# Norms, routing and scatters of the second expert layer inside the last two batches of the second attention

## The chip, the cores and the metric

One core of one Trainium2 chip runs the whole program in one launch. The metric is the device time of an execution in microseconds (us), lower is better, as a median over runs. The kernel is written by hand for the five engines: TensorE (PE, matmuls; PEld is its loading of the stationary operand), VectorE (DVE), ScalarE (ACT), GpSimd (POOL) and SyncE (SP, which here issues DMAs). Each engine runs its own list of instructions in order and waits on semaphores for the others.

## What is computed

Four layers work on x of 8 batches of 256 tokens with 128 numbers each, 2048 tokens in all: a first attention, a first expert layer with two experts a token, a second attention of 16 heads over 256 tokens and 256 context rows a batch, and a second expert layer. The last one is the subject here:

```python
def _L1_ffn_ref(x, Wr, W1, W2):            # x: layernorm of the second attention's result
    E = 8; cap = 2048 // 8                 # 8 experts, 256 rows each
    probs = softmax(xf @ Wr)
    eidx = argmax(probs); p_tok = probs[eidx]
    onehot = one_hot(eidx, E)
    rank = (cumsum(onehot, axis=0) - onehot)[eidx]   # tokens before it, same expert
    keep = rank < cap                                # later ones are dropped
    xe = the kept rows, laid at expert * cap + rank
    ye = relu(xe @ W1[e]) @ W2[e] * p_tok
    y = ye scattered back to the tokens; x + y is the result
```

The rank of a token depends on all tokens before it, not on those behind it.

## The kernel before

Tokens lie in 16 tiles of 128, two tiles a batch. The second attention works through 8 batches of 8 pairs of heads. The Python function `over_batches(eng, step, first, last)` (line 364) writes a batch's steps for one engine: the first three batches are written out, the middle ones are a loop on the chip, and the last one (batch 7) is written out again, followed by a call with `new` false that finishes what lags by one pair. Each of the five engines has its own `step(b, new, old, more)`. Within a step, `p` is the pair of heads and `t` the half of 128 query rows.

For one pair TensorE makes scores (line 1588), the next pair's keys, queries and values in three passes each (lines 1553 to 1555), turns the weights (128x128 transposes, line 1337, the helper of all transposes), multiplies them by the values (line 1641) and by the output matrix (line 1650). VectorE takes the maximum of each row (line 1021) and the reciprocal of each sum (line 998), ScalarE the exponential (line 1281), POOL scales the weights by the reciprocal (line 605), and VectorE and ScalarE copy the turned weights (lines 1028 and 1291). TensorE waits for POOL's scaling before it turns, by `p1_ready`. Once a batch, in the fourth pair of the next one, VectorE adds the attention's result to x (line 1013, semaphore `x3_ready`).

The bank of PSUM for keys, `KB` (bank 4), is free between the copy of a pair's keys and the next pair's keys. Batches 1 and 2 already use it: norms of context tiles are spread over their pairs, and in batch 2 four tiles at a time are turned through `KB`.

After all batches the second expert layer starts. VectorE norms four groups of four tiles (`normalise(16, ...)`, lines 646 to 661), with squares on ScalarE (line 1139) and the power -0.5 on POOL (line 499). TensorE turns the groups, ScalarE copies them to `xmT`, TensorE makes logits of 16 tiles (line 1671), VectorE does softmax, top value and index (lines 1062 to 1080), TensorE makes ranks within a tile and totals of a tile (lines 1675 and 1676), VectorE sums the totals over tiles in four doubling steps and works out each token's slot (lines 1085 to 1109). POOL then scatters 16 tiles of normed rows to DRAM by slot, one indirect DMA a tile:

```python
            inverse_roots(16, 4)
            pool.memset(yg, 0.0).then_inc(yg_zero, 1)
            pool.wait_ge(slots_ready, 1)
            pool.wait_ge(ln_done, 20)
            pool.wait_ge(zeroed, 64)
            for t in range(NT):
```

SP loads the experts' weights at `x3_ready`, waits for all 16 scatters, and gathers all expert rows in one DMA. TensorE turns them (line 1337) and works through 8 experts (lines 1701 and 1692); results go to DRAM and are gathered back by POOL (line 627). Unused slots: index E1*CAP and above is dropped by the scatter.

## Time and profile before

| | |
|---|---|
| median of 3 runs | 1220.44 us (1219.79 to 1225.65) |
| the profiled execution | 1219.08 us, of which the trace spans 1217.0 us |
| busy: PE, PEld | 1019.5 us (84%), 708.0 us (58%) |
| busy: DVE, ACT, POOL | 812.5 us (67%), 641.8 us (53%), 518.5 us (43%) |
| mean granted clock of TensorE | 0.918 |
| chain that ended last | PE 62%, DVE 11%, issue 8%, POOL 8%, SP's queue 4%, DMA 3%, ACT 2% |

Busy time is a share of the whole span. The stages differ: an engine that is nearly full in one stage can be idle in the next, so the stages have to be read apart, by windows and by the timeline. The granted clock is a share of TensorE's full 2.4 GHz; 0.50 is its half level. "issue" in a chain is time in which an engine waited for nothing that the profile shows. Two rows of MATMUL in a trace make one float32 matmul with a small right side, so counts of them are twice those of the code.

### The profile page before, as it was taken

The page shows a single profiled execution, that of the slowest core. Times are in us where ns is not written, and L with a number is a line of the kernel's source. Part 1 is how long each engine was busy: PE and PEld are TensorE (multiplying, and loading weights), DVE is VectorE, ACT ScalarE, POOL GpSimd, SP SyncE. Part 2 cuts the span into 40 slices and gives each one's busy share as a digit, 9 for nine tenths or more (in the row PEclk, how much of TensorE's full clock was granted, in tenths as well). Part 3 has the DMA queues.
Part 4 walks back from the last instruction along what each step waited for, and adds up shares of the span by engine and source line. Part 5 has one row for each costly group of instructions (what it writes and reads, how often), then busy time and mean ns, then how long its engine had stood idle before and what let it go on. Part 6 is the DMA issues. An engine that isn't in the chain of part 4 may idle for free.

```text
span 1217.0 us, 24294 instructions
## 1 busy us (share of the span) xinstructions
PE 1019.5 (84%) x7368; PEld 708.0 (58%) x7368; DVE 812.5 (67%) x2554; ACT 641.8 (53%) x1490; POOL 518.5 (43%) x786
## 2 busy tenths in 40 slices
PE   1475799999999598996999999999999999974190
PEld 1253566666566376774666666666666666643180
DVE  2664799999899354486788867776777667755011
ACT  0343567677767343445666666666666666641020
POOL 3332567667579604413543323333333333322405
PEclk9578799999999799998999999999999999995595
DMA  5258655556544203410000000000000000004212
GB/s 164 72 147 284 187 160 164 168 154 180 151 145 135 68 21 106 130 32 16 19 12 1 1 1 1 1 1 0 0 0 0 0 0 1 1 18 122 66 35 66
DMA packets 88249, 86.14 MB, mean 71 GB/s; under 512 B 9266, under 2 KB 79542, under 8 KB 87664
## 3 DMA queue, kind: packets, MB, share of 16 engines
q1 hardware_dynamic: 84352, 77.64, 21.7%
q0 software_dynamic: 3824, 7.58, 2.2%
q8 instruction: 40, 0.66, 0.2%
q14 instruction: 33, 0.27, 0.1%
HBM read 56.00 MB, written 12.58 MB: 56 GB/s over the span
## 4 chain that ended last, share of the span: by engine, by line
PE 62%; DVE 11%; issue 8%; POOL 8%; SPq 4%; DMA 3%; ACT 2%; POOLq 0%; DVEq 0%; ACTq 0%
PE bank L1337 11%; PE bank L1641 8%; PE bank L1588 8%; PE turned L1337 6%; PE bank L1553 4%; DVE late L843 3%; PE bank L1371 3%; PE bank L1536 3%; PE bank L1554 3%; PE bank L1555 3%; PE bank L1510 2%; PE bank L1409 2%; PE bank L1511 2%; PE bank L1650 2%; SPq L391 2%
## 5 line engine op out<-in xcount | busy, mean ns | idle before, releaser
L605 POOL TENSOR_SCALAR work<-work,small 128x512 f32<-128x512 f32 x256 | 174.1, 692 | 334.7 <-DVE small L998 334.6
L1337 PE MATMUL bank<-const,work 128*128 128x128 f32 (+1 forms) x1232 | 173.9, 281 | 63.4 <-DMA work<-xe_scratch 32.6
L1281 ACT ACTIVATE work<-bank,small 128x512 f32<-128x512 f32 x256 | 174.5, 686 | 85.6 <-DVE small L1021 85.6
L1021 DVE TENSOR_REDUCE small<-bank 128x1 f32<-128x512 f32 x256 | 164.7, 685 | 78.8 <-PE bank L1588 78.8
L843 DVE CUSTOM_DVE_ANT_0 late<-bank,work 128x256 f32<-128x256 f32 x512 | 186.0, 418 | 40.3 <-DMA work<-in_mask 20.9
L1337 PEld LDWEIGHTS bank<-const,work 128*128 128x128 f32 (+1 forms) x1232 | 145.5, 144 | 91.8 <-DMA work<-xe_scratch 32.9
L549 POOL TENSOR_SCALAR late<-late,small 128x256 f32<-128x256 f32 x256 | 121.2, 483 | 105.4 <-DVE small L843 104.0
L1337 PE MATMUL turned<-const,late 128*128 128x128 f32 x1024 | 145.0, 284 | 9.2 <-ACT late L1181 6.2
L1181 ACT ACTIVATE late<-turned 128x512 f32<-128x512 f32 x256 | 138.4, 591 | 26.1 <-PE turned L1337 24.4
L1337 PEld LDWEIGHTS turned<-const,late 128*128 128x128 f32 x1024 | 112.2, 143 | 30.2 <-issue 5.7
L1588 PE MATMUL bank<-keys,high 64*128 64x512 f32 x768 | 124.0, 428 | 5.6 <-ACT work L1281 4.8
L1641 PE MATMUL bank<-pt,late 128*64 128x256 f32 x1024 | 124.6, 385 | 0.0
L1173 ACT ACTIVATE late<-late,small 128x256 f32<-128x256 f32 x128 | 65.1, 509 | 89.6 <-DVE small L843 89.1
L1028 DVE COPY pt<-bank 128x512 f32<-128x512 f32 x128 | 87.9, 686 | 36.4 <-PE bank L1337 36.4
L1588 PEld LDWEIGHTS bank<-keys,high 64*128 64x128 f32 x768 | 62.5, 185 | 55.3 <-issue 22.8
L1409 PE MATMUL bank<-qk 32*128 32x256 f32 x512 | 65.5, 335 | 29.7 <-DVE small L843 19.1
L1641 PEld LDWEIGHTS bank<-pt,late 128*64 128x64 f32 x1024 | 67.8, 136 | 38.5 <-issue 10.8
L1371 PE MATMUL bank<-late,vz 128*32 128x256 f32 x1024 | 82.5, 395 | 0.2 <-ACT late L1181 0.2
L1409 PEld LDWEIGHTS bank<-qk 32*128 32x128 f32 x512 | 39.1, 189 | 72.8 <-DVE small L843 45.4
L1291 ACT ACTIVATE pt<-bank 128x512 f32<-128x512 f32 x128 | 77.2, 603 | 1.4 <-PE bank L1337 1.4
L516 POOL TENSOR_TENSOR small<-small 128x4 f32<-128x4 f32 (+1 forms) x48 | 60.2, 1256 | 23.7 <-DVE small L723 23.7
L1244 ACT ACTIVATE high<-bank 128x256 fp32r<-128x256 f32 x64 | 24.5, 384 | 78.0 <-PE bank L1555 78.0
(226 smaller groups left out, 1695.8 us busy)
## 6 DMA issues: line engine op xcount, KB each, us to landing
work<-in_mask SPq DMA_DIRECT2D x128, 256.0 KB, 3.7
qk<-high SPq DMA_DIRECT2D x128, 64.0 KB
qk<-planes SPq DMA_DIRECT2D x128, 64.0 KB
xs_scratch<-zeros SPq DMA_DIRECT2D x12, 256.0 KB, 3.3
late<-xs_scratch SPq DMA_DIRECT2D x12, 256.0 KB, 5.1
ys_scratch<-work SPq DMA_DIRECT2D x12, 256.0 KB, 2.3
ffnw<-in_W SPq DMA_DIRECT2D x2, 1024.0 KB, 7.2
ffnw<-in_W SPq DMA_DIRECT2D x8, 256.0 KB, 7.0
```

What stands on the lines that cost most here:

```text
L549: pool.tensor_scalar(zs[:, v % 4, 0, t, :], zs[:, v % 4, 0, t, :], -1.0, rowmax[:, v % 4, t:t + 1], ALU.mult, ALU.add).then_inc(shifted_po ...
L605: pool.tensor_scalar(P1[:, n, t, :], P1[:, n, t, :], rc1[:, n, t:t + 1], 1.0, ALU.mult, ALU.mult).then_inc(p1_ready, 1)
L843: dve.tensor_tensor_reduce(zs[:, h % 4, s, t, :], SC[2 * (h % 2) + s][:, t * S:(t + 1) * S], masks[:, (h // 2) % 4, h % 2, t, :], 1.0, LOW ...
L1021: dve.tensor_reduce(nm1[:, 2 * (p % 2) + r, t:t + 1], SA[r][:, :], X, ALU.max, negate=True).then_inc(nm1_ready, 1)
L1028: dve.tensor_copy(PT[:, 2 * (pair[1] % 2) + t, 2:4, :], TU[1][:, :].rearrange("p (t q) -> p t q", t=2)).then_inc(pt1_dve, 1)
L1181: act.activation(weights[:, v % 4, s].rearrange("p k q -> p (k q)"), turned[:, 2 * s * S:2 * (s + 1) * S], ACT.Exp, scale=-1.0).then_inc(e ...
L1281: act.activation(P1[:, n, t, :], SA[r][:, :], ACT.Exp, bias=nm1[:, n, t:t + 1], accum_out=sum1[:, n, t:t + 1]).then_inc(exp1_done, 1)
L1337: return pe.transpose(dst, src, ident)
L1371: i = mm(PO[32 * j:32 * j + 32, (g % 2) * S:(g % 2 + 1) * S], VZ[:, kt, 4 * g + 2 * v + u, :], weights[:, 2 * u + v, s, kt, :], start=(u = ...
L1409: i = mm(SC[2 * (h % 2) + s][:, t * S:(t + 1) * S], qk[rows, sl, t * P:(t + 1) * P], qk[rows, sl, S:2 * S], start=True, stop=True)
L1588: i = mm(SA[r][:, :], q[rows, rot, t * P:(t + 1) * P], k[rows, rot, :], start=(n == 0), stop=(n == 2))
L1641: i = mm(OB[DH1 * r:DH1 * (r + 1), 0:S], V1[:, kt, 2 * v + r, :], PT[:, 2 * (v % 2) + r, kt, :], start=(kt == 0), stop=(kt == 3))
```

## The change

Second expert layer, set 0 is the first twelve tiles (`EARLY` = 12), set 1 the last four.

- Norms of groups 0 to 2 (tiles 0 to 11) stand in batch 6: centring in pairs 0, 3, 5, variance in pairs 1, 4, 6, rescaling in pairs 2, 5, 7. They are turned through `KB` in pairs 4 and 6 of batch 6 and pair 0 of batch 7, and ScalarE copies them from there.
- In batch 7: logits of set 0 in pair 2, softmax and top value in pair 3, index in pair 4, marks in pair 5, ranks and slots in pair 6, the first four scatters in pair 7, eight more right behind POOL's last scaling.
- Ranks are made by TensorE over tiles: the matmul with `before` and one with ones for each distance are added in the same bank, `logit_bank`. A thirteenth, zeroed tile gives the totals of set 0, kept in `sent` for set 1. The doubling steps on VectorE are gone.
- Behind the attention stand group 3 and set 1 alone, then four scatters.
- Batch 6 is written out instead of looped (`last` = 2).
- `xn_tok` moves from `work` to `late`, `yg` from `late` to `work`; the clearing of `yg` waits for the last turned weights.

```diff
+EARLY = NT - 4
...
-        xn_tok = work[:, 0:2048].rearrange("p (t d) -> p t d", t=NT)
+        xn_tok = late[:, 4096:6144].rearrange("p (t d) -> p t d", t=NT)
...
-        yg = late[:, 4096:6144].rearrange("p (t d) -> p t d", t=NT)
+        yg = work[:, 0:2048].rearrange("p (t d) -> p t d", t=NT)
...
+        logit_bank = [w.rearrange("p (t e) -> p t e", e=E1) for w in (banks[4][:, 0:(EARLY + 1) * E1], banks[4][:, 0:4 * E1])]
...
+                        if is_batch(b, B - 2) and t == 1 and p in (1, 4, 6):
+                            inverse_roots({1: 16, 4: 17, 6: 18}[p], 1)
+                        if is_batch(b, B - 1) and p == 7:
+                            if t == 0:
+                                pool.wait_ge(slots_ready, 1)
+                                pool.wait_ge(zeroed, 64)
+                            send(2 * t, 2)
+            over_batches(pool, step, 3, 2)
+            send(4, EARLY - 4)
+            inverse_roots(19, 1)
+            pool.wait_ge(p1_turned, 4 * PAIRS * B)
             pool.memset(yg, 0.0).then_inc(yg_zero, 1)
...
+            pool.wait_ge(slots_ready, 2)
+            send(EARLY, 4)
...
+                        if is_batch(b, B - 2) and t == 1:
+                            if p in (0, 3, 5):
+                                centre({0: 16, 3: 17, 5: 18}[p])
+                            if p in (1, 4, 6):
+                                deviate({1: 16, 4: 17, 6: 18}[p])
+                            if p in (2, 5, 7):
+                                rescale({2: 16, 5: 17, 7: 18}[p])
+                        if is_batch(b, B - 1):
+                            if (p, t) == (2, 1):
+                                shift_logits(0)
+                            if (p, t) == (3, 1):
+                                find_top(0)
+                            if (p, t) == (4, 1):
+                                find_index(0)
+                            if (p, t) == (5, 1):
+                                mark_top(0)
+                            if (p, t) == (6, 1):
+                                number_slots(0)
+            over_batches(dve, step, 3, 2)
             dve.wait_ge(x3_ready, B)
-
-            normalise(16, [(x[:, g, :], xn_tok[:, g, :]) for g in four])
...
+            centre(19)
+            deviate(19)
+            rescale(19)
+            shift_logits(1)
+            find_top(1)
+            find_index(1)
+            mark_top(1)
+            number_slots(1)
...
+            def rank_slots(s):
+
+                pe.wait_ge(oh_ready, s + 1)
+                n, first = (EARLY + 1, 0) if s == 0 else (4, EARLY)
+                mm(logit_bank[s][:, 0:n], before, oneh[:, first:first + n], start=True, stop=False)
+                for d in range(1, n):
+                    i = mm(logit_bank[s][:, d:n], ones[:, :], oneh[:, first:first + n - d], start=False, stop=(d == n - 1))
+                i.then_inc(rank_made, 1)
```

The order on POOL at the end of the second attention, before (line 605 scales weights, 499 is the power of a norm, 616 clears `yg`, 622 scatters):

```order
L605 TENSOR_SCALAR work<-work,small 128x512 [waits rc1_ready]
L605 TENSOR_SCALAR work<-work,small 128x512
L499 TENSOR_TENSOR small<-small 128x4 [waits ln_var] x4
L616 MEMSET late 128x2048
L622 DMA xe_scratch<-work,slot_i 2048x128 [waits zeroed,ln_done,slots_ready]
```

And of the change (615 scales, 503 is the power, 635 clears, 604 scatters):

```order
L615 TENSOR_SCALAR work<-work,small 128x512 [waits rc1_ready]
L615 TENSOR_SCALAR work<-work,small 128x512
L604 DMA xe_scratch<-late,slot_i 2048x128 [waits zeroed,slots_ready]
L604 DMA xe_scratch<-late,slot_i 2048x128
L615 TENSOR_SCALAR work<-work,small 128x512 [waits rc1_ready]
L615 TENSOR_SCALAR work<-work,small 128x512
L604 DMA xe_scratch<-late,slot_i 2048x128 x10
L503 TENSOR_TENSOR small<-small 128x4 [waits ln_var]
L635 MEMSET work 128x2048 [waits p1_turned]
L604 DMA xe_scratch<-late,slot_i 2048x128 [waits slots_ready]
L604 DMA xe_scratch<-late,slot_i 2048x128 x3
```

Two scatters stand between the last two scalings, ten behind them and ahead of the one power that is left; four follow the clearing.

VectorE in batch 7, from pair 6 to pair 7, before (1028 copies turned weights, 998 is the reciprocal of the sums, 1021 the row maximum):

```order
L1028 COPY pt<-bank 128x512 [waits p1_turned]
L998 RECIPROCAL small<-small 128x2 [waits exp1_done]
L1021 TENSOR_REDUCE small<-bank 128x1 [waits s1_made0]
L1021 TENSOR_REDUCE small<-bank 128x1 [waits s1_made1]
```

And of the change (1107 copies, 1061 to 1077 are `number_slots(0)`, 1013 is the reciprocal, 1100 the maximum):

```order
L1107 COPY pt<-bank 128x512 [waits p1_turned]
L1061 COPY small<-bank 128x8 [waits rank_made]
L1062 COPY sums<-bank 128x96
L1067 TENSOR_TENSOR sums<-sums,oneh 128x96 [waits slot_rank,dve_own]
L1069 TENSOR_REDUCE routing<-sums 128x12 [waits dve_own]
L1070 TENSOR_SCALAR routing<-routing 128x12
L1072 TENSOR_TENSOR routing<-routing 128x12 [waits dve_own]
L1073 TENSOR_SCALAR routing<-routing 128x12
L1075 TENSOR_TENSOR routing<-routing 128x12 [waits dve_own]
L1077 CAST slot_i<-routing 128x12 [waits dve_own]
L1013 RECIPROCAL small<-small 128x2 [waits exp1_done]
L1100 TENSOR_REDUCE small<-bank 128x1 [waits s1_made0]
```

The nine slot steps, the first of which waits for the ranks of TensorE, stand ahead of the reciprocal and the maxima.

ScalarE in batch 6, pair 6, of the change (1307 copies queries, 1344 is the exponential, 1354 copies turned weights, 1280 copies turned normed rows, 1303 takes the high parts of the next batch's keys):

```order
L1307 ACTIVATE high<-bank 128x256 [waits q1_made]
L1344 ACTIVATE work,small<-bank,small 128x512 [waits nm1_ready] x2
L1354 ACTIVATE pt<-bank 128x512 [waits p1_turned]
L1280 ACTIVATE xmT<-bank 128x512 [waits d_turned]
L1303 ACTIVATE keys<-xcT 128x256 [waits q1_made]
L1303 ACTIVATE keys<-xnT 128x256
```

The copy of normed rows stands ahead of the high parts, and waits for TensorE's transposes of them; before, nothing stood between the row that is 1354 here and the high parts.

## Rows read from the trace of the kernel before

**Rows 1.** Windows: span; PE, PEld, DVE, ACT, POOL busy (count); clock, DMA share, GB/s.
```profile
1076.00:1092.00 16.00, 12.85 (x92) 7.74 (x90) 5.32 (x11) 6.59 (x16) 2.72 (x4) 1.00 0.00 1
1092.00:1096.00 4.00, 0.00 (x0) 0.00 (x0) 3.79 (x10) 1.26 (x2) 0.00 (x0) 0.68 0.51 194
1096.00:1108.00 12.00, 6.70 (x29) 5.62 (x30) 7.83 (x17) 3.53 (x6) 6.54 (x5) 0.50 1.02 287
1108.00:1152.00 44.00, 5.48 (x24) 5.09 (x24) 8.98 (x73) 0.31 (x1) 15.70 (x16) 0.50 0.15 46
```

**Rows 2.** Timeline behind the second attention: start, duration, engine, line, operation.
```profile
1091.59 0.42 DVE L1013 TENSOR_TENSOR x<-bank,x 128x256 f32<-128x256 f32 x1 [6.39 <-PE bank L1337]
...
1093.70 0.63 ACT L1139 ACTIVATE late<-work 128x512 f32<-128x512 f32 x1 [2.65 <-DVE work L650]
...
1096.09 1.02 POOL L499 TENSOR_TENSOR small<-small 128x4 f32<-128x4 f32 x1 [13.56 <-DVE small L656]
...
1098.41 1.38 POOL L499 TENSOR_TENSOR small<-small 128x4 f32<-128x4 f32 x1 [1.30 <-DVE small L656]
...
1102.75 0.72 DVE L661 TENSOR_TENSOR work<-work,small 128x512 f32<-128x512 f32 x1
...
1103.53 2.11 PE L1337 MATMUL bank<-const,work 128*128 128x128 f32 x8 [0.51 <-DVE work L661]
...
1105.43 6.83 PE L1671 MATMUL bank<-small,xmT 128*128 128x8 f32 x32
```

**Rows 3.** Chain that ended last, in the routing of the second expert layer.
```profile
1114.23 1.20 DVE routing L1073 x16
...
1115.45 2.29 DVE idx L1076 x17
...
1119.57 0.30 DVE sums L1085
...
1123.45 0.18 DVE slot_i L1109
```

**Rows 4.** Timeline: first and last scatter, the gather, and TensorE's restart.
```profile
1124.45 1.11 POOL L622 DMA_INDIRECT xe_scratch<-work,slot_i  x1 [18.96 <-DVE slot_i L1109]
...
1143.75 0.97 POOL L622 DMA_INDIRECT xe_scratch<-work,slot_i  x1 [0.30 <-issue]
...
1145.97 0.72 SPq L391 DMA_DIRECT2D work<-xe_scratch  x1
...
1152.18 1.11 PE L1337 MATMUL bank<-const,work 128*128 128x128 f32 x4 [32.65 <-DMA work<-xe_scratch]
```

**Rows 5.** Timeline of VectorE: line 1013, once a batch of the second attention.
```profile
658.02 0.42 DVE L1013 TENSOR_TENSOR x<-bank,x 128x256 f32<-128x256 f32 x1 [0.66 <-PE bank L1337]
...
725.64 0.42 DVE L1013 TENSOR_TENSOR x<-bank,x 128x256 f32<-128x256 f32 x1 [1.46 <-PE bank L1337]
...
790.35 0.42 DVE L1013 TENSOR_TENSOR x<-bank,x 128x256 f32 x1 [1.60 <-PE bank L1337]
...
855.50 0.42 DVE L1013 TENSOR_TENSOR x<-bank,x 128x256 f32 x1 [1.60 <-PE bank L1337]
```

**Rows 6.** Timeline of TensorE: small matmuls in the first attention.
```profile
319.11 1.95 PE L1387 MATMUL bank<-small,xmT 128*128 128x9 f32 x16
...
338.94 1.89 PE L1395 MATMUL bank<-small,ones 128*128 128x72 f32 x16
```

**Rows 7.** Timeline of the last pair of heads, batch 7 of the second attention.
```profile
1074.42 0.96 PE L1588 MATMUL bank<-keys,high 64*128 64x512 f32 x6
...
1075.42 1.29 DVE L1021 TENSOR_REDUCE small<-bank 128x1 f32<-128x512 f32 x2 [1.72 <-PE bank L1588]
...
1077.70 0.96 PE L1588 MATMUL bank<-keys,high 64*128 64x512 f32 x6 [0.86 <-ACT work L1281]
...
1077.94 1.36 POOL L605 TENSOR_SCALAR work<-work,small 128x512 f32<-128x512 f32 x2 [2.79 <-DVE small L998]
...
1081.17 1.36 POOL L605 TENSOR_SCALAR work<-work,small 128x512 f32<-128x512 f32 x2 [1.86 <-DVE small L998]
```

More of the change, by code:

```diff
@@ L242, in build @@
         n_blocks, first_block, past_block = tiny(E0), tiny(E0), tiny(E0)
+        sent = tiny(E1)
         place_f = sb("place_f", [P, 2 * NT])
@@ L595, in _, with send @@
             inverse_roots(8, 4)
+            def send(first, n):
+                for t in range(first, first + n):
+                    pool.indirect_dma_start(xe_dram, bass.IndirectOffsetOnAxis(slot_i[:, t:t + 1], 0), xn_tok[:, t, :], None,
+                                            bounds_check=E1 * CAP - 1, oob_is_err=False).then_inc(scattered, 16)
             def step(b, new, old, more):
@@ new lines, in find_top @@
+            def find_top(s):
+                part = slice(EARLY * s, EARLY + 4 * s)
+                dve.wait_ge(r_exp, s + 1)
+                did(dve.tensor_reduce(wsum[:, part], probs8[:, part], X, ALU.add))
+                settle()
+                did(dve.reciprocal(wsum[:, part], wsum[:, part]))
+                settle()
+                did(dve.tensor_tensor(probs8[:, part], probs8[:, part], bc(wsum[:, part], E1), ALU.mult))
+                settle()
+                for t in range(part.start, part.stop):
+                    did(dve.max(top8[:, t, :], probs8[:, t, :]))
```

199 lines of the change are left out of this document (109 added, 90 removed).

## The prediction

> **What bounds the kernel now.** I read the windows view of the end first. The last 16 us of the second attention have 12.85 us of matmul work at the full clock. Then come 60 us, to 1152, in which it works 12.2 us (6.70 and 5.48), at the half level of its clock, 0.50 [rows 1]. The reader is to see that no engine is full there: one chain of single steps runs from engine to engine. The timeline shows it. The last addition of the second attention starts at 1091.59 and ends at 1092.01 (T0 below). Four groups of four token tiles are normed one after another on VectorE, and the last rescale starts at 1102.75, T0+10.7 [rows 2]. Logits take 6.83 us, until 1112.26, T0+20.2 [rows 2]. Routing takes until 1123.62, T0+31.6, with sixteen maxima in 1.20 us and sixteen index searches in 2.29 us [rows 3]. Sixteen scatters start from 1124.45 to 1143.75, 1.28 us apart, POOL being busy all through. The gather of all expert rows is issued at 1145.97, and TensorE starts again at 1152.18, T0+60.2 [rows 4]. Behind that nothing changes but addresses, so the gain is how much earlier than T0+60.2 TensorE restarts, and the price is how much later T0 comes.
>
> **What is left behind T0: four tiles.** Step by step, in us after T0:
> - One centring: the first square started at 1093.70, T0+1.7, and took 0.63 [rows 2]. Reduce and scale of the variance take 0.9 (two VectorE steps of which the first reads the squares), so the variance stands at 3.3.
> - The power on POOL takes 1.02 alone [rows 2]. POOL must be free: behind its last scaling, at 1081.17 for 1.36 us [rows 7], it now has ten scatters, 10 x 1.28 = 12.8 us and some 0.3 to begin. Before, that scaling ended at 1082.53, 9.5 us ahead of T0, so the scatters end at T0+3.7. The power ends at 4.8, not at 4.4.
> - Rescale 0.72 [rows 2]: 5.5. Four transposes, half of the 2.11 us for eight [rows 2]: 6.6. A copy of 0.6: 7.3. Eight matmul halves for the logits at 6.83/32 = 0.213 us [rows 2]: 1.75 with the start, 9.05.
> - From logits to the maxima 1.97 us passed before (1112.26 to 1114.23) [rows 2, 3]; with a quarter of the columns I take 1.6. Four maxima 0.3, four indices 0.6 [rows 3]. Marks 0.5 and a rank of four matmuls, eight halves at 0.213, 1.8. From the ranks to the slots 4.06 us passed (1119.57 to 1123.63) [rows 3]; the sums over tiles, eight of its steps, are gone because TensorE now adds earlier tiles into the same bank, and I take 1.7. Slots stand at 15.5.
> - First scatter 0.83 later, four starts over 4.0, then 2.2 to the gather's issue and 6.2 to TensorE [rows 4]: 28.8.
>
> The weights of the experts are no bound: they are issued at T0 as before, and the DMA engines carry them by T0+16 (287 GB/s in the 12 us from 1096) and only 46 GB/s after [rows 1]. **Gain: 60.2 - 28.8 = 31.4 us.** Bounds: 29.5 if the smaller VectorE steps are no shorter, 33 if the power does not wait and the starts are shorter.
>
> **What the second attention pays.** It has eight pairs of heads a batch.
> - *Norms of twelve tiles (batches 6 and 7).* Four additions of attention output mark four batches: 658.02, 725.64, 790.35, 855.50 [rows 5]. The stretch of 67.62 us holds in the kernel before the same kind of work: two centrings, three rescales, three variances and two groups of transposes through the keys' bank. The next is 64.71, the one in the loop 65.15. So two groups cost 2.9 us, three 4.4, and a batch written out instead of looped is 0.4 shorter. Together +4.0. One thing has no counterpart in those rows: in pair 6 ScalarE copies the turned rows, and so waits for TensorE, ahead of splitting the next batch's keys and values, for which TensorE waits. Between 0 (no wait) and 1.25 (the transposes and the copy in full): +0.9, since the batch change is where the queue has least slack.
> - *Logits of twelve tiles,* pair 2: in the first attention sixteen small halves took 1.95 us [rows 6], so 24 take 2.9. Within the batch TensorE is the engine that sets the pace, so I put it all on the path. VectorE's subtraction ends while TensorE makes the next scores.
> - *Routing on VectorE,* pairs 3 to 5: 1.7, 1.8 and 0.5 us. A centring of 1.6 in the same place was within the cost above, so +0.4 in all, with bounds of 0 and 4.0.
> - *Ranks,* pair 6: 13 matmuls, 26 halves. Sixteen such halves of the first attention took 1.89 [rows 6]; so 3.1 us, on the path. Then VectorE takes 2.0 for nine slot steps *ahead of* the reciprocal for which POOL's scaling waits, and of the row maxima. Of the scores at 1074.42 the maxima started at 1075.42, 1.0 later, and the next scores at 1077.70 [rows 7]. The maxima can now start only 2.2 after the ranks, so the chain slips by 1.2 and some: +1.3. TensorE stands idle for about 2 us here.
> - *Scatters,* pair 7: two scatters between POOL's last two scalings. The last scaling at 1081.17 is one for which TensorE waits. POOL had 1.9 us free before it (from 1079.30) and needs 2.7 for the two [rows 4, 7]: +0.8, and up to 0.4 for the start of the first: +1.0.
>
> Sum: 4.0 + 0.9 + 2.9 + 0.4 + 4.4 + 1.0 = **13.6 us later T0**. Low bound 7.5 (three transpose groups, logits and ranks on TensorE alone), high bound 27 (VectorE's added work, three times 3.2 us of norm steps and 6.5 of routing, TensorE's 8 and POOL's 2.7, end to end).
>
> **Weighed against the skill.** POOL's power took 1.02 us, but 1.38 beside VectorE's rescale with two operands in SBUF [rows 2]. That is the row for such contention, and the sum above takes 1.02, since VectorE waits for the last power and is idle.
> The Trainium skill, SBUF — State Buffer, section "SBUF: two separate sides", says that VectorE and GpSimd lock a port pair against each other for a whole instruction, and that this also holds up the descriptors of DMAs issued from GpSimd. By that rule the last centring, 0.7 us, could stop one of the scatters still queued at T0, the power would end at 5.5, and the gain would be 30.7 instead of 31.4. The row agrees in kind, with 0.36 us.
>
> **How the numbers follow.** 31.4 - 13.6 = 17.8 us less. The profiled execution took 1219.08 us (span 1217.0 and 2.1 around it), so it would take 1201.3; the median of the runs before, 1220.44, lies 1.4 above it, and the forecast for a median is **1202.6**. The range, 1194 to 1214, goes from a cheap attention (7.5 later) with the forecast gain, to the stalls below. What a measurement can tell here is about 0.5%, 6.1 us: faster is below 1214.3, slower above 1226.5.
>
> **Rivals.**
> 1. *VectorE becomes the bound* of batches 6 and 7 and all added work is serial: T0 27 later, 1220.4 - 4.4 = 1216. For it: VectorE steps stand ahead of reciprocals in order. Against: the marks above, where 7 us of added VectorE work cost 2.9 together with the transposes. 0.06.
> 2. *The stall in pair 7 lets the clock fall.* TensorE's clock went from 1.00 to a mean of 0.68 in the 4 us after its work ended and then stood at 0.50 [rows 1]. If the idle 2 us behind the ranks do the same, the rest of the attention, 12.85 us of matmul time, can double: up to 1215, likeliest 1209. Against: 3.2 us of gaps spread over the last 16 us left it at 1.00 [rows 1]. 0.10. The Trainium skill, TensorE: Matmul & The Clock Gate, section "Part 1: The HAM clock gate", has an idle engine fall to half clock; by that rule this rival's price is the one just worked out.
> 3. *Scatters hang behind the weight load.* Ten scatters are queued before T0 and up to three fall into the load. If those end late, by the 6 us of one busy transfer (the gather's 6.2 [rows 4]), the last power does: 1209. Against: the sixteen starts were 1.28 apart and none waited for another. 0.07.
> 4. *Slower than before: the clock falls in batch 6 and stays.* The place is the first copy that ScalarE makes ahead of the keys' split in pair 6. A pair takes 8.1 us (64.71/8), most of it TensorE's work, so each pair at half level costs up to 8 us. From 2.2 pairs on the gain is gone, from three pairs on the kernel is over 0.5% slower; with all nine pairs to the end, up to 1275. For it: there are eight new waits of TensorE. Against: in the stretch of 67.62 us with two such groups no batch doubled [rows 5]. 0.05.
> 5. *The change does less than it says:* the last four tiles wait for something of all sixteen, above all POOL's order (power, clearing, four scatters). The clearing of 1.8 us ends at T0+6.6, ahead of the slots, so it hides; if not, at most 2 us. It is within the range.
>
> **Chances.** Forecast 0.72, rivals 0.06, 0.10, 0.07 and 0.05. Faster by over 0.5%: 0.72, rivals 3 and most of 2, a little of 1: 0.87. Within 0.5%: 0.08. Slower: 0.05.
>
> **What would show it.** In the new profile the addition that ends the attention lies at about 1105 (13.6 later), with TensorE restarting 28.8 us after it and its clock at 1.00 up to there. Per pair, 2.9 us more in pair 2, some 4.4 between pairs 6 and 7 of the last batch with about 2 us of idle TensorE waiting for VectorE or POOL, and ten scatters in a row that end 3 to 4 us after T0. The step is wrong where T0 comes less than 8 or more than 20 us later, or where the restart takes under 27 or over 31 us. A pair in batch 6 or 7 of over 15 us speaks for rival 4; a gap between scatters during the weight load for rival 3.

## The result, and the profile after

| | before | the change |
|---|---|---|
| median | 1220.12 us (1219.0 to 1225.65, 4 runs) | 1201.55 us (1201.02 to 1205.59, 4 runs) |
| ratio to before | | 0.9846, interval 0.981 to 0.9883 |
| profiled execution, its span | 1219.08 us, 1217.0 us | 1201.79 us, 1200.0 us |
| last addition of the second attention (start) | 1091.59 | 1105.74 |
| TensorE restarts on the expert rows | 1152.18 | 1134.50 |
| from that restart to the end of the span | 64.9 us | 65.5 us |

The change is 1.5% faster. The forecast was 1202.6 us, within 1194 to 1214. Of all executions in this document one, of the same changed kernel in a later series (e10), took 1707.49 us at a mean granted clock of 0.555; it is in no median below.

The first view is the windows view of the kernel after, the stretches that answer to [rows 1] (columns as there: span, busy time of PE, PEld, DVE, ACT and POOL, granted clock, DMA share, GB/s):

```profile
1070.00:1106.00 36.00, 32.39 (x217) 22.28 (x216) 16.38 (x41) 14.68 (x37) 17.47 (x22) 0.91 0.05 16
1106.00:1110.00 4.00, 0.00 (x0) 0.00 (x0) 2.64 (x6) 0.63 (x1) 3.04 (x4) 0.72 0.59 205
1110.00:1122.00 12.00, 4.86 (x20) 4.27 (x20) 4.23 (x28) 0.83 (x2) 2.36 (x2) 0.50 1.03 302
1122.00:1134.00 12.00, 0.00 (x0) 0.00 (x0) 0.00 (x0) 0.00 (x0) 3.97 (x4) 0.50 0.36 102
```

What the reader is to see: the 60 us of single steps have become 28, POOL has four scatters left there in place of sixteen that started over 19 us, and the weight load (302 GB/s until 1122) still ends before the gather is issued at 1128.27. One number is new: the clock, 0.91 in a stretch where it stood at 1.00 before.

The timeline shows the chain that is left. T0, the end of the last addition, is now 1106.16:

```profile
1105.74 0.42 DVE L1092 TENSOR_TENSOR x<-bank,x 128x256 f32<-128x256 f32 x1 [6.39 <-PE bank L1405]
...
1108.23 0.97 POOL L604 DMA_INDIRECT xe_scratch<-late,slot_i  x1 [0.30 <-issue]
...
1109.56 1.04 POOL L503 TENSOR_TENSOR small<-small 128x4 f32<-128x4 f32 x1 [0.35 <-DVE small L932]
...
1111.38 1.11 PE L1405 MATMUL bank<-const,late 128*128 128x128 f32 x4 [5.67 <-DVE late L938]
...
1113.18 1.87 PE L1662 MATMUL bank<-small,xmT 128*128 128x8 f32 x8 [0.69 <-ACT xmT L1280]
...
1121.20 0.17 DVE L1077 CAST slot_i<-routing 128x4 uint32<-128x4 f32 x1
1122.16 1.04 POOL L604 DMA_INDIRECT xe_scratch<-late,slot_i  x1 [9.80 <-DVE slot_i L1077]
...
1126.07 0.97 POOL L604 DMA_INDIRECT xe_scratch<-late,slot_i  x1 [0.30 <-issue]
...
1128.27 0.72 SPq L394 DMA_DIRECT2D work<-xe_scratch  x1
...
1134.50 3.67 PE L1405 MATMUL bank<-const,work 128*128 128x128 f32 x16 [14.62 <-DMA work<-xe_scratch]
```

The last of the ten scatters queued behind the last scaling ends at T0+3.0, and the power starts 0.35 us after POOL came free, released by VectorE's variance: it does not wait for the scatters. The slots stand at T0+15.2, and TensorE restarts at T0+28.34.

What the attention pays is best read between two rows of VectorE, the addition that opens the stretch (985.26 now) and the last one (above):

```profile
985.26 0.42 DVE L1092 TENSOR_TENSOR x<-bank,x 128x256 f32<-128x256 f32 x1
...
1058.44 0.40 DVE L1092 TENSOR_TENSOR x<-bank,x 128x256 f32<-128x256 f32 x1
```

985.26 to 1105.74 is 120.48 us; the same two additions of the kernel before were 106.00 apart (985.59 to 1091.59). So T0 came **14.5 us later**. To see which pairs of heads paid, I use a row that VectorE runs once a pair (the low part of the keys, L1003 now, L988 before), and take its distance from pair to pair:

| stretch, batch and pair | before | after | what was added |
|---|---|---|---|
| batch 6, pairs 3, 4, 5 | 8.49, 8.01, 8.01 | 8.35, 8.59, 8.42 | norm steps, first turn |
| batch 6, pair 6 | 8.63 | 10.75 | second turn, its copy ahead of the keys' split |
| batch 7, pair 0 | 7.99 | 8.57 | third turn |
| batch 7, pair 2 | 7.98 | 12.37 | logits of twelve tiles |
| batch 7, pairs 3, 4, 5 | 8.36, 7.99, 8.01 | 8.37, 8.00, 7.98 | routing on VectorE |
| batch 7, row of pair 6 to the last addition | 21.09 | 27.46 | ranks, slot steps, two scatters |

Norms cost 3.6, the logits 4.4, the routing nothing, and the end 6.4. The steps of the first norm group, in pairs 0 to 2 of batch 6, lie ahead of the opening addition; the pairs there took 8.01, 7.99 and 7.99, against 7.99, 7.98 and 7.99 before, so these steps were free; its turn, in pair 4, is in the table.

The pair that paid most for the norms, in the timeline of the kernel after (batch 6, pair 6):

```profile
1010.15 0.65 PE L1405 MATMUL bank<-const,late 128*128 128x128 f32 x4
1010.74 0.97 PE L1679 MATMUL bank<-keys,high 64*128 64x512 f32 x6
1010.84 0.60 ACT L1280 ACTIVATE xmT<-bank 128x512 f32<-128x512 f32 x1 [1.13 <-PE bank L1405]
1011.34 0.41 ACT L1303 ACTIVATE keys<-xcT 128x256 fp32r<-128x256 f32 x1
...
1012.42 0.42 DVE L992 TENSOR_TENSOR keys<-xnT,keys 128x256 fp32r<-128x256 f32 x1
...
1012.94 0.47 PE L1621 MATMUL bank<-keys,split 128*128 128x512 f32 x1 [1.24 <-issue]
```

ScalarE stood still for 1.13 us until TensorE had turned the normed rows, copied them in 0.60, and only then took the high parts of the keys; VectorE's low parts (L992) end at 1012.84, and TensorE starts at 1012.94, after 1.24 us without work. The profile names no releaser for that wait ("issue"); that it is for the split follows from these times and from e4 below.

Pair 2, TensorE's timeline:

```profile
1045.47 2.85 PE L1662 MATMUL bank<-small,xmT 128*128 128x8 f32 x24
...
1050.11 1.91 PE L1405 MATMUL bank<-const,work 128*128 128x128 f32 x8
```

and TensorE's windows of one microsecond there (span, busy PE, granted clock, DMA share, GB/s):

```profile
1048.00:1049.00 1.00, 1.00 (x9) 1.00 0.00 0
1049.00:1050.00 1.00, 1.00 (x5) 0.86 0.00 0
1050.00:1051.00 1.00, 1.00 (x6) 0.50 0.06 16
...
1053.00:1054.00 1.00, 1.00 (x7) 0.94 0.00 0
```

The logits took the 2.85 us that they were priced at (2.9). Behind them the clock was at 0.50, the 1.2 GHz level, for a little over 3 us, although the records show TensorE busy all of the time, and eight transposes that took 1.03 us in the next pair took 1.91.

The ranks, in the timeline of the last batch:

```profile
1082.50 2.76 PE L1671 MATMUL bank<-oneh,ones 128*128 128x96 f32 x24
...
1085.30 0.17 DVE L1061 COPY small<-bank 128x8 f32<-128x8 f32 x1 [4.09 <-PE bank L1671]
...
1086.98 0.16 DVE L1013 RECIPROCAL small<-small 128x2 f32<-128x2 f32 x1
...
1087.23 1.36 POOL L615 TENSOR_SCALAR work<-work,small 128x512 f32<-128x512 f32 x2 [6.74 <-DVE small L1013]
...
1087.98 1.97 PE L1405 MATMUL bank<-const,work 128*128 128x128 f32 x8 [1.82 <-POOL work L615]
```

and its windows:

```profile
1086.00:1087.00 1.00, 0.16 (x2) 1.00 0.00 0
1087.00:1088.00 1.00, 0.02 (x1) 0.63 0.00 0
1088.00:1089.00 1.00, 1.00 (x5) 0.50 0.00 0
...
1094.00:1095.00 1.00, 1.00 (x10) 0.96 0.20 66
```

Here the stall was foreseen: 1.82 us in which TensorE waits for POOL's scaling, POOL for VectorE's reciprocal, and that for nine slot steps. The clock falls in it, at 1087.3, and stays at half level until 1094.1, 6.8 us. This is what rival 2 of the prediction described.

### The profile page after: what moved, and what is told of

It reads as the page before. It is cut to its first block, busy times and chain, and to the rows that moved or that the text cites. A ratio compares the mean times of both kernels' runs of the same rounds, so it can differ in the third digit from the quotient of the medians.

```text
span 1200.0 us, 24169 instructions
## 1 busy us (share of the span) xinstructions
PE 1025.5 (85%) x7398; PEld 713.0 (59%) x7398; DVE 811.0 (68%) x2560; ACT 642.4 (54%) x1491; POOL 519.5 (43%) x787
## 4 chain that ended last, share of the span: by engine, by line
PE 64%; DVE 10%; issue 8%; POOL 8%; SPq 4%; DMA 3%; ACT 2%; POOLq 0%; DVEq 0%; ACTq 0%
PE bank L1405 12%; PE bank L1738 8%; PE bank L1679 8%; PE turned L1405 6%; PE bank L1621 4%; DVE late L857 3%; PE bank L1439 3%; PE bank L1604 3%; PE bank L1623 3%; PE bank L1622 3%; PE bank L1578 2%; PE bank L1477 2%; PE bank L1579 2%; PE bank L1747 2%; SPq L394 2%
## 5 line engine op out<-in xcount | busy, mean ns | idle before, releaser
L1679 PEld LDWEIGHTS bank<-keys,high 64*128 64x128 f32 x768 | 63.2, 187 | 53.6 <-issue 22.7
L1477 PE MATMUL bank<-qk 32*128 32x256 f32 x512 | 65.3, 334 | 29.0 <-DVE small L857 18.4
L520 POOL TENSOR_TENSOR small<-small 128x4 f32<-128x4 f32 (+1 forms) x48 | 60.3, 1259 | 23.7 <-DVE small L737 23.6
```

Source lines behind the costliest of these rows:

```text
L1477: i = mm(SC[2 * (h % 2) + s][:, t * S:(t + 1) * S], qk[rows, sl, t * P:(t + 1) * P], qk[rows, sl, S:2 * S], start=True, stop=True)
L1679: i = mm(SA[r][:, :], q[rows, rot, t * P:(t + 1) * P], k[rows, rot, :], start=(n == 0), stop=(n == 2))
```

## The experiments

Two questions stood at the start: what lets the clock fall, and which of the added waits cost anything. For the clock, **theory A** is that a run of narrow matmuls (8 columns in the logits, up to 104 in the ranks) lets it fall, however busy TensorE looks; its rival behind the ranks is the stall, the 1.82 us without work. For the waits, **theory B** is that TensorE waits for the slot steps and for the two scatters between the scalings, and **theory C** that ScalarE's copy holds up the split of the keys. The names are those of the expectations.

In four runs TensorE has extra work whose result is unused (e2, e9) or the same again (e8, e9, e12). e10, e11 and e12 repeat the change, e6 and e8. All but e6, e10 and e11 were executed once.

Single executions differ in the part ahead of all edits: the addition that opens the stretch lay between 983.41 and 990.05 us in the fourteen traces. So the measure is a distance inside the trace: from that addition to TensorE's restart, 166.59 us before. "Behind T0" is the part of it after the last addition. The measure leaves out what follows the restart: 64.9 us before, 65.3 to 66.0 in the change and ten of the runs, 66.8 in e3 and 66.9 in e5.

| kernel | opening addition to restart | against before | T0 later by | behind T0 | clock below 1.00 before T0 |
|---|---|---|---|---|---|
| before | 166.59 | | | 60.17 | nowhere |
| the change | 149.24 | -17.35 | 14.5 | 28.34 | pair 2; behind the ranks |
| e1, logits spread | 146.25 | -20.3 | 11.7 | 28.09 | nowhere |
| e2, run broken | 148.66 | -17.9 | 13.7 | 28.55 | behind the ranks |
| e3, slots and sends late | 144.31 | -22.3 | 9.7 | 28.17 | nowhere |
| e4, copy behind | 146.23 | -20.4 | 11.4 | 28.45 | pair 2 |
| e5, norms only | 165.64 | -0.95 | 3.8 | 55.44 | nowhere |
| e6, all together | 143.01 | -23.6 | 8.3 | 28.30 | nowhere |
| e7, sends behind | 149.19 | -17.4 | 14.5 | 28.25 | pair 2; behind the ranks |
| e8, run doubled | 151.72 | -14.9 | 17.3 | 28.03 | pair 2 |
| e9, doubled and broken | 155.18 | -11.4 | 20.4 | 28.33 | batch 6, pair 6; behind the ranks |
| e10, the change again | 146.38 | -20.2 | 11.55 | 28.41 | nowhere |
| e11, all together again | 143.04 | -23.55 | 8.3 | 28.33 | nowhere |
| e12, run doubled again | 153.07 | -13.5 | 18.5 | 28.19 | pair 2; behind the ranks |

**e1: the logits in three groups of four tiles,** behind pair 7 of batch 6 and pairs 1 and 2 of batch 7, each shifted at once.

```diff
-                        if is_batch(b, B - 1) and (p, t) == (2, 1):
+                        if is_batch(b, B - 2) and (p, t) == (7, 1):
                             pe.wait_ge(k1_ready, N + 2)
                             make_logits(0)
+                        if is_batch(b, B - 1) and t == 1 and p in (1, 2):
+                            pe.wait_ge(k1_ready, N + 2)
+                            make_logits(p)
...
```

> Logits of the first twelve tiles are made four tiles at a time, behind pair 7 of batch 6 and pairs 1 and 2 of batch 7, and each group is shifted at once; nothing else differs from the change. Theory A (the run of 24 narrow matmul halves, 2.85 us, is what lets TensorE's clock fall in pair 2): each of the three pairs is 0.9 to 1.2 us longer than 8.0, together 2.7 to 3.6 instead of the 4.4 us of the changed kernel, and the granted clock is 1.00 in all of them. Rival (the price is that of the added work and waits, wherever it stands): 4.4 us or more together, with a clock below 1.00 somewhere in them. The last stretch of the attention, from pair 6 on, is unchanged at 27.5 us in both.

Measured: 1203.15 us in one execution. The three pairs took 8.97, 8.99 and 8.98, so each group costs 0.97 to 1.0, 2.9 together, where the twelve tiles in one run cost 4.4 in the change. The clock stayed at 1.00, as theory A has it. The last stretch was 26.09, where 27.5 had been expected: it has the same ranks and the same stall of 1.82 us, and no fall. So a run of 26 narrow halves and a stall of this length, even together, do not bring the clock down every time.

**e2: the run of logits broken** by a matmul of 256 columns after every third tile (its result is unused).

```diff
                     i = mm(logit_bank[s][:, t - EARLY * s], xmT[:, t * P:(t + 1) * P], WrT, start=True, stop=True)
+                    if s == 0 and t in (2, 5, 8):
+                        mm(KB[:, S:2 * S], ident, xmT[:, 0:S], start=True, stop=True)
```

> As the change, with a matmul of 256 columns (both operands already there, result unused) behind tiles 2, 5 and 8 of the twelve logit matmuls in pair 2 of batch 7, so that TensorE has more work and the same waits but no long run of narrow matmuls. Theory A: the clock stays at 1.00 and the pair takes 8.0 + 2.9 + three times 0.4, 12.0 to 12.4 us, no more than the 12.37 of the change although there is more work. Rival (any added TensorE work or wait of this length costs the clock): clock 0.50 for some 3 us and a pair of 13.6 us or more.

Measured: 1205.94 us. In pair 2 the clock stayed at 1.00, and the pair took 12.07: the 1.3 us over 10.77 (what e10 below shows without a fall) are the three added matmuls. Behind the ranks the clock fell, at 1091. So the fall there does not need the one in pair 2.

**e3: the slot steps behind the maxima of pair 7, and no scatter between POOL's scalings;** eight of the twelve go ahead of the last power and four behind it.

```diff
-                            if (p, t) == (6, 1):
+                            if (p, t) == (7, 0):
                                 number_slots(0)
...
-                        if is_batch(b, B - 1) and p == 7:
-                            if t == 0:
-                                pool.wait_ge(slots_ready, 1)
-                                pool.wait_ge(zeroed, 64)
-                            send(2 * t, 2)
...
-            send(4, EARLY - 4)
+            pool.wait_ge(slots_ready, 1)
+            pool.wait_ge(zeroed, 64)
+            send(0, 8)
             inverse_roots(19, 1)
+            send(8, EARLY - 8)
```

> As the change, with the nine slot steps of VectorE behind the maxima of pair 7 instead of ahead of them, no scatter between POOL's last two scalings, eight scatters behind the last one, then the power of the last norm, then four more. Theory B (the slot steps ahead of the reciprocal, and the two scatters, are waits of TensorE): the stretch from the keys of pair 6 of batch 7 to the last addition, 27.5 us in the change and 21.1 before, loses the idle 1.8 us and up to 1 us at the scatters. Whether the clock falls tells which cause it had there: if the narrow run of 26 halves alone (3.1 us) is enough, it still falls and the stretch takes 25.3 to 26.3; if the idle time was needed, it stays at 1.00 and the stretch takes 24.0 to 24.6. Rival (the stretch is bound by the ranks and by PE's own work): 27 us or more. Behind the attention TensorE restarts 27.8 to 28.4 us later (28.3 in the change), as the power no longer waits.

Measured: 1201.81 us, last stretch 24.33. Three rows of its timeline:

```profile
1087.90 1.10 PE L1403 MATMUL bank<-const,work 128*128 128x128 f32 x8
...
1090.29 0.96 PE L1677 MATMUL bank<-keys,high 64*128 64x512 f32 x6 [0.86 <-ACT work L1342]
...
1094.75 1.09 PE L1403 MATMUL bank<-const,work 128*128 128x128 f32 x8 [0.59 <-POOL work L615]
```

The transposes behind the ranks start without a wait, where the change had 1.82. The clock stayed at 1.00 behind the ranks, but it did so also in four executions that keep the stall (e1, e4, e8, e10), so this one does not tell whether the stall was needed. It stayed at 1.00 in pair 2 as well, which took 10.76 and which the edit does not touch. So pair 2's fall is not there in every execution. Of the 4.9 us that e3 gains on the change up to the restart, 1.3 are lost again behind it (66.8 against 65.5), for a reason that no run shows.

**e4: ScalarE's copy of the turned rows behind the keys' split** in batch 6, pair 6 (two statements exchanged).

```diff
+                        if t == 1 and more and p == 6:
+                            kv_highs(b + 1)
                         if is_batch(b, B - 2) and t == 1 and p in (4, 6):
                             copy_normed(p // 2 - 2, KB[:, :])
...
-                        if t == 1 and more and p == 6:
-                            kv_highs(b + 1)
```

> As the change, with ScalarE's copy of turned rows in pair 6 of batch 6 behind the split of the next batch's keys instead of ahead of it. Theory C (the copy, which waits for TensorE's transposes, holds up the split): the pair falls from 10.75 us to 9.6 to 10.1. Rival (VectorE's variance step or the transposes set it): 10.5 to 10.9. All other pairs within 0.1 us of the change.

Measured: 1200.54 us. Pair 6 took 9.04 instead of 10.75: the order of these two statements costs 1.7 us, more than the 0.65 to 1.15 expected; e6 and e11 show 9.05. The other pairs were to stay within 0.1 us, and all did but the last stretch, 26.10: the fall behind the ranks did not come in this execution. So of the 3.0 us that e4 gains on the change, 1.7 are the edit's. Restart is at the change's distance behind T0.

**e5: only the norms early;** logits, routing, ranks and all sixteen scatters behind the attention, as before the change, but in two sets. The part of the diff for VectorE:

```diff
-                            if (p, t) == (2, 1):
-                                shift_logits(0)
...
             deviate(19)
             rescale(19)
+            shift_logits(0)
             shift_logits(1)
...
```

> Only the norms of the first twelve tiles stay in batches 6 and 7; logits, routing, ranks and all sixteen scatters stand behind the attention, in two sets one after the other. Theory (the gain lies in logits, routing and twelve scatters, not in the norms): the attention ends 3.3 to 3.9 us later than before, the norm steps of the last group end 5 us earlier than the four groups did, logits of all tiles take 6.8 us again and the scatters 19.3, and the two sets' small steps and 34 rank halves at the half clock add some 7 us; so TensorE restarts 57 to 62 us after the last addition (60.2 before, 28.3 in the change) and the kernel is 0 to 6 us slower than the kernel before. Rival (the norms are what was on the path): restart under 52 us after it, the kernel faster than before by 4 us or more.

Measured: 1224.3 us in one execution, beside 1215.58 to 1224.6 of the kernel before in the same job. T0 is 3.8 later, and the restart comes 55.44 behind it, a little less than the 57 to 62 that I had expected. Over both parts 0.95 us is gained, and 2.0 are lost behind the restart, too little to see in the time of one execution. The gain of the change is in what follows the norms.

**e8 and e12: the twelve logits made twice in a row,** 48 halves in place of 24, and the same file again.

```diff
-                for t in range(EARLY * s, EARLY + 4 * s):
+                for t in list(range(EARLY * s, EARLY + 4 * s)) * (2 - s):
```

> As the change, with each of the twelve logit matmuls of pair 2 in batch 7 made twice in a row over the whole set, 48 narrow halves instead of 24. Theory A (an unbroken run of narrow matmuls lets the clock fall, the sooner the longer it is; the run of 2.85 us does it in some executions only): the clock falls within the run in this execution, and the pair takes 15.4 us or more. Rival (the narrow run is as good as any other work for the clock): clock 1.00 and 13.6 to 13.9 us.

> The kernel with 48 narrow halves in pair 2 of batch 7 once more, to see whether a run of this length lets the clock fall in a second execution. Theory A: it does, from inside the run on, and the pair takes 15.4 us or more. Rival (the fall is chance here as with 24 halves): 1.00 and 13.6 to 13.9 us.

Measured: 1204.47 and 1205.85 us; pair 2 took 16.57 and 16.58. The windows of e8:

```profile
1045.00:1049.00 4.00, 4.00 (x37) 1.00 0.02 4
1050.00:1055.00 5.00, 5.00 (x19) 0.50 0.00 0
```

The run started at 1044.92, and the clock fell within it, 4.3 us after its start (4.5 in e12), with no idle time for TensorE before it. That is what theory A says. The run took 6.52 us, 3.67 more for 24 more halves, against 2.85 for the first 24.

**e9: the doubled run, broken** by the same 256 columns after every third tile, eight matmuls in all.

> As the run with 48 narrow halves, with a matmul of 256 columns behind every third tile, eight in all. Theory A: clock 1.00 through the whole pair, 16.5 to 17.3 us, all of it work at the full clock. Rival (the length of the added work, narrow or wide, decides): clock 0.50 for 3 us or more and a pair of 18.5 us or more.

Measured: 1206.51 us. The pair took 17.02, and over the whole of it TensorE's clock stood at 1.00:

```profile
1044.00:1058.00 14.00, 14.00 (x100) 1.00 0.00 1
```

The same 48 halves, and no fall there. But one showed in a third place, batch 6, pair 6, which the edit does not touch:

```profile
1012.00:1013.00 1.00, 0.32 (x3) 0.78 0.08 16
1013.00:1016.00 3.00, 3.00 (x12) 0.50 0.00 0
```

It is where TensorE waits 1.24 us in the change. That pair took 12.21 instead of 10.75. It is the place of rival 4, but the clock came back after 3 us. In the nine other executions that keep that order the clock stayed at 1.00 there.

**e7: only the scatters moved behind the last scaling,** the slot steps left where the change has them (the second half of e3's diff).

> As the change, with only the scatters moved: none between the last two scalings, eight behind the last, then the power, then four; VectorE's slot steps stay ahead of the reciprocal. The last stretch was 26.1 us where the clock stayed up and 24.3 with both edits. Theory: the two scatters cost 0.8 to 1.1 us, so it takes 25.0 to 25.3 us at the full clock (26.2 to 26.8 if the clock falls behind the ranks). Rival (the slot steps cost nothing, the scatters all of it): 24.3 to 24.6.

Measured: 1202.51 us. The last stretch took 27.46, as in the change, and not less; the expectation missed. Its clock fell as in the change, in pair 2 and behind the ranks. With that fall the last reciprocal comes late: at 1094.89 in the change, where the two scatters were done by 1094.77, and at 1094.87 here. So they had delayed nothing there. For the price at full clock e10 has to be read.

**e10: the change again, the same file,** five rounds.

> The changed kernel once more, beside the version with all four edits on the same chip. Its ratio to the kernel before is again 0.981 to 0.988. Its profile tells whether the two falls of the clock belong to the program: theory A says that they come where 24 and 26 narrow halves stand in a row, but not in every execution; so it shows 1.00 or 0.50 in the pair after the logits (12.4 us with the fall, 10.8 to 11.0 without) and behind the ranks (27.5 us with it, 26.1 without). A fall in any other place of batches 6 and 7 would speak against it.

Measured: median 1201.82 us of five (1199.82 to 1208.15) beside 1222.08 of before. These medians stand as 0.983; the ratio on record is 0.9864, interval 0.9831 to 0.9896. In the profiled one, the windows and three rows of the timeline:

```profile
1045.00:1050.00 5.00, 5.00 (x46) 1.00 0.00 0
...
1087.00:1094.00 7.00, 5.32 (x40) 1.00 0.06 18
```

```profile
1087.34 1.09 PE L1405 MATMUL bank<-const,work 128*128 128x128 f32 x8 [1.83 <-POOL work L615]
...
1093.28 1.38 POOL L615 TENSOR_SCALAR work<-work,small 128x512 f32<-128x512 f32 x2
...
1094.07 1.09 PE L1405 MATMUL bank<-const,work 128*128 128x128 f32 x8 [1.40 <-POOL work L615]
```

This is the change with no fall at all: pair 2 took 10.77, the last stretch 26.11, and T0 came 11.55 later instead of 14.5. So the two falls cost 1.6 and 1.35 us, 3.0 together, and whether they come differs between executions of one program. POOL's scaling starts right behind the second scatter, and TensorE waits 1.40 us for it, against 0.59 in e3. The scatters cost 0.8 at full clock. Of e3's 1.8 us (26.11 to 24.33) the other 1.0 belongs to the slot steps: TensorE waits 1.83 us behind the ranks here, and in e3 only 0.86, for ScalarE, as before the change [rows 7].

**e6 and e11: all of it together,** e1, e3 and e4, and the ranks in two groups, seven matmuls in pair 5 and six in pair 6, VectorE keeping the first half in between. Five rounds each.

```diff
...
+                            for d in range(1, 7):
+                                i = mm(logit_bank[0][:, d:EARLY + 1], ones[:, :], oneh[:, 0:EARLY + 1 - d], start=False, stop=(d == 6))
+                            i.then_inc(rank_made, 1)
...
+                            for d in range(7, EARLY + 1):
+                                i = mm(logit_bank[0][:, d - 7:6], ones[:, :], oneh[:, 0:EARLY + 1 - d], start=(d == 7), stop=(d == EARLY))
+                            i.then_inc(rank_made, 1)
```

> The change with all four edits: logits by groups of four tiles in three pairs, ScalarE's copy behind the split of the keys, slot steps behind the maxima of pair 7 with scatters all behind the last scaling and the power between them, and the ranks in two groups of seven and six matmuls in pairs 5 and 6. From the pairs measured one by one: the last addition 7.6 to 9 us later than before (14.5 in the change), TensorE's restart 27.8 to 28.4 us behind it, the clock at 1.00 in batches 6 and 7; 1194 to 1198 us where the change takes 1201.5, a ratio to the kernel before of 0.979 to 0.983. Rival (the clock falls once in most executions, wherever small matmuls stand): 1198 to 1200.

> The version with all four edits once more. Theory: 3 to 7 us less than the changed kernel of the same chip, of which 6.2 are later or shorter pairs in the trace; clock 1.00 through batches 6 and 7 again, as no run of narrow matmuls is longer than 1.7 us. Rival (chance made the first execution quick): within 2 us of the changed kernel, or a clock that falls in it.

Measured: 1197.59 us (1194.84 to 1201.56), ratio 0.9808, interval 0.9776 to 0.9841; and 1195.95 us (1191.08 to 1203.78) beside 1201.82 of the change in the same series, ratio to before 0.98, interval 0.9765 to 0.9836. T0 comes 8.3 later in both. Pair 5 took 9.7 and the last stretch 22.7, so ranks, slot steps and scatters together cost 3.3 us (1.7 + 1.6) instead of the change's 6.4. The windows of e6 over the last two batches:

```profile
1000.00:1050.00 50.00, 49.57 (x346) 1.00 0.00 1
1050.00:1101.00 51.00, 48.12 (x342) 1.00 0.03 9
```

The clock stands at 1.00 in both executions. This version beats both kernels: by the trace it is 6.2 us shorter than the change with its falls and 3.35 shorter than the change without.

## Why the prediction came out as it did

The forecast time was 1.05 us off, and the main mechanism was as predicted: a chain of single steps became shorter by about what was forecast, at about the forecast price. Some terms of that price were wrong, and that they nearly cancel is luck. Without the two falls of the clock, which come in some executions only and were no part of the sum, T0 came 11.55 later and not 13.6 (e10).

- **The chain behind T0: right but for one step.** 28.34 against 28.8, and 28.0 to 28.6 in all twelve traces that have this chain (e5 has another). The step: the power was to wait for the scatters until T0+3.7. The ten took 12.5 us and not 13.1, ended at T0+3.0, and the power did not wait; it ended at T0+4.4. Nor did the last centring stop a scatter: the one beside it took 0.97 us like the rest.
- **T0 later by 13.6: 14.5 measured, by terms that missed to both sides.**
  - Norms 4.0 + 0.9: measured 3.6. The parts are off in opposite directions: the copy ahead of the keys' split was taken at 0.9, with 1.25 as the upper end, and e4 gives 1.7. The bound held the transposes and the copy, and left out that ScalarE waits 1.13 us before it copies. The rest of the norms took about 1.9, not 4.0, and the steps ahead of the opening addition nothing. That the distance between two batches' marks [rows 5] is all due to two such groups was an assumption; what else it holds no run shows.
  - Logits 2.9: 4.4 in the profiled execution, 2.8 in e10. The term was right for the work, and left out the clock.
  - Routing 0.4: measured 0. VectorE's steps fit beside TensorE.
  - Ranks 3.1, slot steps 1.3, scatters 1.0, together 5.4: 6.4 with the clock's fall, 5.0 without (26.11 - 21.09). By e3 and e10 the slot steps cost 1.0 and the scatters 0.8, which leaves 3.2 for the ranks. These three terms were right within 0.3, and the idle time behind the ranks, forecast at about 2 us, was 1.82.
- **Rival 2 came true in part.** The clock fell at the stall behind the ranks as described, and cost 1.35 us. The rival let it stay at half level to the end of the attention, for 6 us and more of added time; it came back at 1094, while TensorE still had work. What I had not thought of is the fall in pair 2, and the trace of before had a sign of it that I did not read. I took the length of the sixteen halves in the first attention from [rows 6], and not the clock behind them. These are TensorE's windows there in the kernel before (the run goes from 319.11 to 321.06):

```profile
320.00:321.00 1.00, 1.00 (x12) 1.00 0.45 35
321.00:322.00 1.00, 1.00 (x10) 1.00 1.05 372
322.00:323.00 1.00, 1.00 (x9) 0.53 0.86 243
323.00:324.00 1.00, 1.00 (x9) 0.50 0.52 134
```

TensorE is busy in every microsecond and the clock goes to 0.50 one microsecond behind the run. Whoever takes a price from a run should read such windows behind it too.

The Trainium skill, TensorE: Matmul & The Clock Gate, section "Part 1: The HAM clock gate", has the clock follow how busy the engine has been. Idle stretches agree (1087, and the stretch behind T0). In pair 2 the records show TensorE busy for all of each microsecond, and the clock fell to 0.50 none the less: there the busy share of the records does not foretell the clock, and the measurement decides.
- **Rivals 1, 3, 4 and 5.** Rival 1 (VectorE the bound) is refuted by the routing's 0. Rival 3 is refuted by the ten scatters, 1.28 us apart, the last two of them beside the load. Rival 4's place showed a fall in one of ten executions (e9), and that lasted a little over 3 us and cost 1.5. Rival 5: the four tiles wait for nothing of all sixteen. The clearing had ended 9.8 us before the slots' scatter.
- **The end:** 65.5 us instead of 64.9 behind the restart, which I had put at no change. The sixteen transposes there took 3.67 instead of 3.28. The granted clock was back at 1.00 at 1138.5, 4.0 us behind the restart, and before the change 2.7 us behind it (1154.9). What sets that moment no run shows.

Adding up: 31.8 gained behind T0, 14.5 paid ahead of it, 0.6 paid at the end, 0.3 gained in the part ahead of all of it: 17 us between the spans, 17.8 forecast.

**What stays open.** What brings the clock down in pair 2 is shown as far as this: it fell within a doubled run of narrow matmuls in both executions (e8, e12), and not in the same run broken by wide ones, of which there is one execution (e9). For 24 halves it came in three executions of five (the change, e4, e7; not e3, e10), and not at all when they were spread (e1, e6, e11) or broken (e2). Together that is five of seven executions with an unbroken run and none of five without; twelve executions dealt out at random would fall so in about 3 of 100 cases. So the run's part in it is likely, and not certain. The run alone is not enough either: three other runs of sixteen narrow halves stand in every one of the fourteen traces, and no fall followed any of them (the last section). Behind the ranks it came in five of nine with the change's order (the change, e2, e7, e9, e12; not e1, e4, e8, e10). Run and stall stand next to each other there, and no kernel had the one without the other in that place in enough executions: e3, with the run and no stall, had none in its only one, and e6 and e11 took both away. Why an execution has it or not is unknown, and no experiment moved a run in time without changing something else.

## What to carry to other kernels

Work whose inputs are complete early can move out of a chain of single steps into a stage that one engine paces, at that engine's price: here 11.5 to 14.5 us for 32 us. It pays only when the chain's expensive steps move with it: norms alone moved nothing (e5), and norms with logits, routing and scatters moved 17.

Put each moved wait behind the instructions for which the pacing engine waits, not ahead of them. The copy ahead of the split (1.7 us), the slot steps ahead of the reciprocal (1.0) and the scatters ahead of the last scaling (0.8) were all one exchange of neighbours.

Where narrow matmuls can be spread over several places at no price, spread them: three groups cost 2.9 us (e1), the one run 2.8 or 4.4. That this kept the clock up is likely and not proven. In any case read the granted clock microsecond by microsecond behind each run of them.

## What the runs showed of the hardware

- TensorE's clock fell from 1.00 to 0.50 during or behind a run of narrow matmuls with TensorE busy in every record: behind 24 halves of 8 columns (2.85 us) in three of five executions, within 48 halves in two of two.
- Behind the first run of sixteen halves of 9 columns (1.95 us) in the first attention, which no edit touched, the clock fell in 11 of the fourteen traces, the kernel before among them; in the change's own trace, e10 and e12 it stayed at 1.00. It is one of the things that move the opening addition from one execution to the next: from that run to the next one, of sixteen halves with 72 columns at most, 19.8 us passed where it fell once (before, 319.11 to 338.94) and 18.25 where it did not (the change, 317.76 to 336.01).
- The same kind of run can pass without a fall. Sixteen halves of 9 columns stand at 430.20 in the trace of the kernel before, and sixteen of up to 72 columns at 338.94 and 444.78; behind none of the three did the clock fall, in any of the fourteen traces. The first of them, with the window around it (columns as in [rows 1]):

```profile
430.20 1.85 PE L1387 MATMUL bank<-small,xmT 128*128 128x9 f32 x16
```

```profile
428.00:438.00 10.00, 10.00 (x67) 8.18 (x65) 2.97 (x9) 5.76 (x11) 0.00 (x0) 1.00 0.01 2
```

- The falls were short where work followed: the clock stood at 0.50 for 3.4 us in pair 2 and 6.8 behind the ranks in the change, which cost 1.6 and 1.35 us. Behind the ranks in e2 it was 3.4 us, and 0.85 of cost.
- The price of a fall can hide another: beside it the two scatters cost nothing (e7 against the change, both 27.46), and 0.8 us without it (e10 against e3).
